# Expert layers for two batches at once on halves and quarters of the array, third layer transposed

### What does this kernel compute?

```
def _L0_ffn_ref(x, Wr, br, W1, b1, g1, be1, m1, v1, W2, b2, g2, be2, m2, v2, Wo, bo):
    feat = jnp.mean(x, axis=0)
    w = jax.nn.softmax(feat @ Wr + br, axis=-1)
    h = jnp.einsum('bfd,edh->bfeh', x, W1) + b1
    h = jax.nn.relu(_bn(h, g1, be1, m1, v1))
    h = jnp.einsum('bfeh,ehk->bfek', h, W2) + b2
    h = jax.nn.relu(_bn(h, g2, be2, m2, v2))
    y = jnp.einsum('bfeh,ehd->bfed', h, Wo) + bo
    return jnp.einsum('bfed,fe->bfd', y, w)
...
    h = h + _L0_attn_ref(_layernorm(h, axis=-1), ...)
    h = h + _L0_ffn_ref(_layernorm(h, axis=-1), ...)
```

### Which lines change?

Both batches of a half are handled in one step, so there are eight steps q instead of sixteen. `lnT` holds batch 0 in partitions 0 to 63 and batch 1 in 64 to 127. The first layer is two matmuls, each on 64 rows of the array and all 128 columns; for batch 1 the two experts of a pair stand in the other order. The second layer is four matmuls on the four 64x64 quarters. The third layer has the weights as the stationary side, on 64 columns of the array for each batch, and gives the output transposed (channels on partitions); ScalarE copies it out once a half (`turn`), TensorE transposes it back (`back`), and VectorE adds it to `htok` in two sums. Of the two batches' second-layer activations, one stays on ScalarE; the other is a scale and add on VectorE, with its maximum against zero taken in the product that follows. The router sums over the batches in one K = 128 matmul for each block of 128 tokens. The constants of three normalisations (12 columns) come from one chain of small VectorE operations instead of two chains of 4 columns, and the weights of the second layer need no zeroed tile. The order of the steps after the attention is written out.

```diff
...
-def cycle(g):
-
-    e, p = divmod(g, NPAIR)
-    return (*((("first", g + 1), ("relu", g + 1)) if g + 1 < LAST else ()), ("second", g), ("out", g), ("mix", g),
-            *((("third", g - 1),) if g else ()), *((("combine", e - 1),) if e and not p else ()))
-
-
-CHAIN = (
-    (("finish", 3, 0),), (("finish", 3, 1),), (("finish", 3, 2),), (("finish", 3, 3),), (("finish", 3, 4), ("norm", 2, 0)),
-    (("norm", 2, 1),), (("norm", 2, 2),), (("route", 1, 1), ("route", 1, 2), ("route", 1, 3)))
 EPILOGUE = (
-    ("weigh", 3, 6), ("weigh", 3, 7), ("kept", 3),
-    *(step for g in range(LAST) for step in (*cycle(g), *(CHAIN[g] if g < len(CHAIN) else ()))),
-    ("third", LAST - 1), ("combine", UNITS - 1))
+    ("weigh", 3, 6), ("weigh", 3, 7), ("kept", 3), ("first", 1), ("relu", 1), ("second", 0), ("out", 0), ("finish", 3, 0),
+    ("mix", 0), ("first", 2), ("relu", 2), ("finish", 3, 1), ("second", 1), ("out", 1), ("third", 0), ("finish", 3, 2),
+    ("mix", 1), ("first", 3), ("relu", 3), ("finish", 3, 3), ("second", 2), ("finish", 3, 4), ("norm", 2, 0), ("out", 2),
+    ("norm", 2, 1), ("third", 1), ("mix", 2), ("second", 3), ("out", 3), ("third", 2), ("norm", 2, 2), ("mix", 3),
+    ("first", 4), ("relu", 4), ("route", 1, 1), ("third", 3), ("second", 4), ("out", 4), ("turn", 0), ("first", 5),
+    ("relu", 5), ("second", 5), ("out", 5), ("route", 1, 2), ("back", 0), ("first", 6), ("relu", 6), ("route", 1, 3),
+    ("combine", 0), ("second", 6), ("out", 6), ("mix", 4), ("first", 7), ("relu", 7), ("third", 4), ("mix", 5),
+    ("second", 7), ("out", 7), ("third", 5), ("mix", 6), ("third", 6), ("mix", 7), ("third", 7), ("turn", 1),
+    ("back", 1), ("combine", 1))
...
-        w2bd = scan[:, 0:2, :].rearrange("p a (b t) -> p (a b) t", t=P)
-        fsc, fbi = sb("fsc", [P, 2, NPAIR]), sb("fbi", [P, 2, NPAIR])
+        w2p = scan[:, 0:2, :].rearrange("p a (b t) -> p (a b) t", t=P)
+        fsc, fbi = sb("fsc", [P, 3 * NPAIR]), sb("fbi", [P, 3 * NPAIR])
...
-        f1, f3 = ff[0:2], ff[6:6 + NPAIR]
-        f2 = (ff[2], ff[3], act_s[:, 0, :], act_s[:, 1, :])
-        wbc = ((ff[4], ff[5], ff[10], ff[11]), [sb(f"wbc1_{p}", [P, CT])[:] for p in range(NPAIR)])
+        f1, f2 = (ff[0:2], ff[2:4]), (ff[8:10], ff[10:12], (act_s[:, 0, :], act_s[:, 1, :]))
+        wbc = (ff[4:8], [sb(f"wbc1_{p}", [P, CT])[:] for p in range(NPAIR)])
+        yT = ctxs
...
-            sp.wait_ge(sem("w2_zero"), 1)
-            for e in range(2):
-                load("ld_f", w2bd[E * e:E * e + E, :, E * e:E * e + E], a["w2"][e])
+            sp.wait_ge(sem("states"), NQ * B)
+            load("ld_f", w2p.rearrange("p a t -> p (a t)"), a["w2"])
...
-                        t0 = b * T + c * CT
-                        af(lnT[0:E, t0:t0 + CT], bank[6 if j else m][0:E, :], ACT.Copy, "lnT")
+                        af(lnT[E * b:E * b + E, c * CT:(c + 1) * CT], bank[6 if j else m][0:E, :], ACT.Copy, "lnT")
...
@@ -597,28 +583,37 @@
                 elif k == 3:
                     for p in range(NPAIR):
                         act.wait_ge(sem("pe_wbc"), c * NPAIR + p + 1)
-                        af(wbc[c][p], bank[4 * c + p % 2], ACT.Copy, "wbc")
-
-            def first_activation(g):
-
-                p = g % NPAIR
-                if g == 0:
+                        af(wbc[c][p], bank[6 * c + p % 2], ACT.Copy, "wbc")
+
+            def first_activation(q):
+
+                p = q % NPAIR
+                if q == 0:
                     act.wait_ge(sem("fcols"), 1)
-                act.wait_ge(sem("pe_f1"), g + 1)
-                if g >= 2:
-                    act.wait_ge(sem("pe_f2"), g - 1)
-                af(f1[g % 2], bank[g % 2], ACT.Relu, "f1", scale=fsc[:, 0, p:p + 1], bias=fbi[:, 0, p:p + 1])
-
-            def second_activation(g):
-                p = g % NPAIR
-                act.wait_ge(sem("pe_f2"), g + 1)
-                if g >= 4:
-                    act.wait_ge(sem("f3"), g - 3)
-                af(f2[g % 4], bank[f2_bank(g)], ACT.Relu, "f2", scale=fsc[:, 1, p:p + 1], bias=fbi[:, 1, p:p + 1])
+                if q >= 2:
+                    act.wait_ge(sem("pe_f2"), q - 1)
+                for b in range(B):
+                    act.wait_ge(sem("pe_f1"), B * q + b + 1)
+                    i = 2 * b * NPAIR + p
+                    af(f1[q % 2][b], bank[b], ACT.Relu, "f1", scale=fsc[:, i:i + 1], bias=fbi[:, i:i + 1])
+
+            def second_activation(q):
+                i = NPAIR + q % NPAIR
+                act.wait_ge(sem("pe_f2"), q + 1)
+                if q >= 3:
+                    act.wait_ge(sem("pe_f3"), q - 2)
+                af(f2[q % 3][0], bank[2], ACT.Relu, "f2", scale=fsc[:, i:i + 1], bias=fbi[:, i:i + 1])
+
+            def turn(c):
+                act.wait_ge(sem("pe_f3"), NPAIR * (c + 1))
+                act.wait_ge(sem("pe_ctx"), UNITS)
+                if c:
+                    act.wait_ge(sem("pe_back"), c)
+                af(yT, bank[3], ACT.Copy, "yT")
...
-            for l, name in enumerate(("f1", "f2")):
-                o = SCOL[name][0]
-                fb, fg, fbe, fm, fv = (cols[:, o + NPAIR * j:o + NPAIR * (j + 1)] for j in range(5))
-                link(v.tensor_scalar(rv[:, 0:NPAIR], fv, EPS_BN, None, ALU.add))
-                rsqrt(rv[:, 0:NPAIR], NPAIR)
-                link(v.tensor_tensor(fsc[:, l, :], fg, rs[:, 0:NPAIR], ALU.mult))
-                link(v.tensor_tensor(fbi[:, l, :], fb, fm, ALU.subtract))
-                link(v.tensor_tensor(fbi[:, l, :], fbi[:, l, :], fsc[:, l, :], ALU.mult))
-                link(v.tensor_tensor(fbi[:, l, :], fbi[:, l, :], fbe, ALU.add))
+            o, m = SCOL["norms"][0], 3 * NPAIR
+            fb, fg, fbe, fm, fv = (cols[:, o + m * j:o + m * (j + 1)] for j in range(5))
+            link(v.tensor_scalar(rv[:], fv, EPS_BN, None, ALU.add))
+            rsqrt(rv[:], m)
+            link(v.tensor_tensor(fsc[:], fg, rs[:], ALU.mult))
+            link(v.tensor_tensor(fbi[:], fb, fm, ALU.subtract))
+            link(v.tensor_tensor(fbi[:], fbi[:], fsc[:], ALU.mult))
+            link(v.tensor_tensor(fbi[:], fbi[:], fbe, ALU.add))
...
-            def combine(e):
-
-                u = EXPERT_UNITS[e]
-                dve.wait_ge(sem("pe_f3"), NPAIR * (e + 1))
-                v.tensor_tensor(fin[:, u * TC:(u + 1) * TC, :], htok[:, u * TC:(u + 1) * TC, :],
-                                bank[3][:, 0:TC * E].rearrange("p (n e) -> p n e", n=TC), ALU.add
-                                ).then_inc(sem("fin"), 1)
-
-            def mix(g):
-
-                e, p = divmod(g, NPAIR)
-                dve.wait_ge(sem("wbc"), NPAIR * (e // B) + p + 1)
-                dve.wait_ge(sem("f2"), g + 1)
-                if e:
-                    dve.wait_ge(sem("pe_f3"), g - NPAIR + 1)
-                v.tensor_tensor(f3[p], f2[g % 4], wbc[e // B][p], ALU.mult).then_inc(sem("f3"), 1)
+            def second_activation(q):
+                i = NPAIR + q % NPAIR
+                dve.wait_ge(sem("pe_f2"), q + 1)
+                if q >= 3:
+                    dve.wait_ge(sem("pe_f3"), q - 2)
+                v.tensor_scalar(f2[q % 3][1], bank[4], fsc[:, i:i + 1], fbi[:, i:i + 1], ALU.mult, ALU.add
+                                ).then_inc(sem("f2_pre"), 1)
+
+            def mix(q):
+
+                dve.wait_ge(sem("wbc"), q + 1)
+                dve.wait_ge(sem("f2"), q + 1)
+                dve.wait_ge(sem("f2_pre"), q + 1)
+                w = wbc[q // NPAIR][q % NPAIR]
+                x, y = f2[q % 3]
+                v.tensor_tensor(x, x, w, ALU.mult).then_inc(sem("f3"), 1)
+                v.scalar_tensor_tensor(y, y, 0.0, w, ALU.max, ALU.mult).then_inc(sem("f3"), 1)
+
+            def combine(c):
+
+                dve.wait_ge(sem("pe_back"), c + 1)
+                y = bank[5].rearrange("p (n b e) -> p n b e", n=TC, b=B)
+                for b in range(B):
+                    at = slice((b * NC + c) * TC, (b * NC + c + 1) * TC)
+                    v.tensor_tensor(fin[:, at, :], htok[:, at, :], y[:, :, b, :], ALU.add).then_inc(sem("fin"), 1)
 
             steps = {"windows": windows, "tail": tail, "setup": setup, "maxima": region_max, "finish": finish,
...
-                        o, t0 = bank[4 * c + 2][:, n * NE:(n + 1) * NE], c * CT + n * P
-                        mm(o, lnT[:, t0:t0 + P], c64("wr", P), start=True, stop=False)
-                        last = mm(o, lnT[:, T + t0:T + t0 + P], c64("wr", P), start=False, stop=True)
+                        t0 = c * CT + n * P
+                        last = mm(bank[4 * c + 2][:, n * NE:(n + 1) * NE], lnT[:, t0:t0 + P], c64("wr", P), start=True, stop=True)
                     last.then_inc(sem("pe_r"), 1)
...
                     pe.wait_ge(sem("wTb"), c + 1)
-                    pe.wait_ge(sem("ld_f"), 16 * 3)
+                    pe.wait_ge(sem("ld_f"), 16 * 2)
+                    if c:
+                        pe.wait_ge(sem("wT"), c + 1)
                     for p in range(NPAIR):
```

(145 more changed lines are left out.)

### Where does the old version spend its time?

One profiled execution on the slowest core, in us unless ns is written; L12 is line 12 of the kernel. 1 busy time (PEld: TensorE's weight loads), 2 busy tenths in 40 slices (PEclk: granted clock), 3 DMA queues, 4 the chain that ended last, 5 costly groups with the idle time before them and its releaser, 6 DMA issues.

```text
span 428.4 us, 4954 instructions
## 1 busy us (share of the span) xinstructions
PE 313.1 (73%) x1741; PEld 159.8 (37%) x1741; DVE 234.9 (55%) x689; ACT 176.9 (41%) x288; POOL 78.6 (18%) x87
## 2 busy tenths in 40 slices
PE   3041737649297248496699999999888879986996
PEld 3030213524144243262133434334343442654564
DVE  3587143894771766869856856866831230253121
ACT  0001423026266004143256665575476644444452
POOL 7777777740000110000120000000000000000000
PEclk9999955669669759588579999999999987998799
DMA  5711111110019993019973000000000000000000
GB/s 137 146 28 28 25 28 26 25 18 0 1 71 207 162 224 50 1 50 245 180 200 51 0 2 2 1 2 2 0 2 1 2 0 0 2 13 2 12 13 14
DMA packets 25497, 21.08 MB, mean 49 GB/s; under 512 B 4840, under 2 KB 21564, under 8 KB 25404
## 3 DMA queue, kind: packets, MB, share of 16 engines
q1 hardware_dynamic: 23424, 18.65, 20.9%
q0 software_dynamic: 2048, 2.10, 2.7%
HBM read 12.36 MB, written 8.39 MB: 48 GB/s over the span
## 4 chain that ended last, share of the span: by engine, by line
PE 56%; DVE 21%; POOL 7%; ACT 7%; issue 6%; DMA 1%; SPq 0%; DVEq 0%; ACTq 0%
PE ps L1201 8%; POOL prob L429 7%; PE ps L1235 7%; PE ps L1177 5%; PE ps L1318 3%; PE ps L1334 3%; PE ps L1343 3%; PE ps L1004 3%; PE ps L1113 3%; PE ps L1216 2%; PE ps L1207 2%; ACT bias L451 2%; PE ps L1095 2%; PE ps L1051 2%; PE ps L1138 2%
## 5 line engine op out<-in xcount | busy, mean ns | idle before, releaser
L451 ACT ACTIVATE prob<-ps 128x512 f32<-128x512 f32 x128 | 72.5, 595 | 43.1 <-PE ps L1201 37.9
L429 POOL DMA_INDIRECT prob<-in_table,idx x64 | 64.0, 1000 | 20.1 <-issue 19.2
L886 DVE TENSOR_REDUCE mx<-ps 128x1 f32<-128x96 f32 (+6 forms) x56 | 36.6, 654 | 31.5 <-PE ps L1177 31.4
L1201 PE MATMUL ps<-qst,kst 102*128 102x512 bf16 (+9 forms) x232 | 49.9, 295 | 1.2 <-ACT prob L451 0.7
L1177 PE MATMUL ps<-kst,qst 96*128 96x512 bf16 x128 | 43.7, 430 | 7.3 <-DVE mx L892 7.3
L888 DVE TENSOR_REDUCE mx<-ps 128x1 f32<-128x864 f32 (+6 forms) x56 | 36.3, 648 | 1.1 <-PE ps L1177 1.1
L1235 PE MATMUL ps<-prob,vt 128*32 128x512 f32 x256 | 35.6, 631 | 0.0
L451 ACT ACTIVATE bias<-ps,fbi,fsc 128x512 f32<-128x512 f32 x24 | 18.5, 777 | 22.5 <-PE ps L1318 21.1
L451 ACT ACT_TABLE_LOAD x9 | 11.5, 1283 | 37.7 <-DVE sc L727 37.6
L440 POOL COPY bias<-pend 64x1024 f32<-64x1024 f32 x4 | 4.2, 1038 | 122.7 <-DMA skewed<-bias 95.6
L1201 PEld LDWEIGHTS ps<-qst,kst 102*128 102x128 bf16 (+2 forms) x232 | 17.5, 99 | 18.3 <-ACT prob L451 10.3
(11 more groups left out here) (217 smaller groups left out, 508.8 us busy)
## 6 DMA issues: line engine op xcount, KB each, us to landing
skewed<-bias SPq DMA_DIRECT2D x4, 1536.0 KB, 11.6
bias<-skewed SPq DMA_DIRECT2D x8, 512.0 KB, 7.8
query_key_parts<-part SPq DMA_DIRECT2D x6, 256.0 KB, 2.0
qst<-query_key_parts SPq DMA_DIRECT2D x12, 128.0 KB, 5.7
kst<-query_key_parts SPq DMA_DIRECT2D x12, 128.0 KB, 6.2
prob<-in_table,idx POOLq DMA_INDIRECT x64, 2.4
w<-in_w SPq DMA_DIRECT2D x1, 576.0 KB, 13.8
bias<-in_x SPq DMA_DIRECT2D x1, 544.0 KB
```

Of the source, the lines that this page charges most:

```text
L429: pool.indirect_dma_start(emb[:, n, k, :], None, a["table"], bass.IndirectOffsetOnAxis(ap=idx[:, k, n:n + 1].bitcast(U32), axis=0)).then_i ...
L451: nc.scalar.activation(out, in_, func, **kw).then_inc(sem(done), 1)
L886: v.tensor_reduce(mx[:, b, n, h, 0:1], s1024[:, 0:lo], AX.X, ALU.max)
L1201: return mm(o[:, q0 - t0:q1 - t0], kst[0:rows_, b, h, k * P:(k + 1) * P], qst[0:rows_, b, h, q0:q1], start=start, stop=True, skip_group_ch ...
```

### What were the times without the change?

| | before |
|---|---|
| median of 3 runs | 436.18 us |
| profiled execution, its own time | 429.99 us |
| its span in the profile | 428.4 us |
| TensorE busy (PE) | 313.1 us, 73% |
| VectorE busy (DVE) | 234.9 us, 55% |
| ScalarE busy (ACT) | 176.9 us, 41% |
| mean granted TensorE clock | 0.856 |

### What was predicted before the run?

TensorE was taken to bound the last 70 us. Savings of 8 us before the last normalised input and 17 us behind it, 25 us in all, led to a forecast of 410 us, range 402 to 418.

### Faster or slower?

New time over old: 0.9576, so faster.

| | before | after |
|---|---|---|
| median | 435.43 us (4 runs, 433.91 to 436.59) | 415.27 us (4 runs, 410.22 to 416.70) |
| ratio, 95% interval | | 0.9576 (0.9521 to 0.9631) |
| profiled execution, its span | 429.99 us, 428.4 us | 415.32 us, 413.4 us |
| first expert matmul, last normalised input, last sum | 355.95, 387.15, 425.72 us | 360.32, 384.49, 410.70 us |
| the stretch of expert layers | 69.8 us | 50.4 us |

What follows compares the result with a forecast made beforehand.

Steps and rivals of the forecast that it cites:

- TensorE bounds the expert layers: Last 70 us: sixteen steps' matmuls share one in-order queue, over 3.4 us busy a step; ScalarE and VectorE have room.
- The loop of 3 us: Each merged step: first layer, two activations, first layer again limit it to about 3 us, eight steps 24 us.
- Halves and quarters run side by side, each layer at about one full pass: Expert layers: matmuls on separate array parts overlap, so TensorE wants about 3 us a step for both batches.
- 8 us saved before the last normalised input: First stretch of expert layers: half the layer work between chain links moves that input from 387.2 to an estimated 379 us.
- 17 us saved behind the last normalised input, 21 us left: From last normalised input to last sum: 38.5 us before, 21 us forecast, a saving of 17 us.
- four steps at 3 us: After the last normalised input: the four remaining merged steps, forecast at 12 us of the 21.
- 7 for the second half's router: After the last normalised input: the routing, forecast at about 7 us of the 21.
- 2 for the end: Kernel end: the extra evacuation, transposes and two sums, forecast at about 2 us of the 21.
- The shorter chain of normalisation constants is small: Normalisation constants: dropping some was called small beside the 25 us saving; no size of its own given.
- The way to slower: the halves run one after another, 441 us: Expert layers: eight full-length matmuls a step, nearly 7 us, 55 us for eight; slower by over 1% had chance 0.03.

### Why the prediction came out nearly right

The forecast was 410 us (402 to 418) and clearly faster; the kernel takes 415.27 us. The main cause: TensorE, which bounds the expert layers, has less and cheaper work there, because one array pass now serves both batches and the third layer is transposed. Its busy time in these layers falls from 63.2 to 40.0 us and they take 50.4 instead of 69.8 us. Two steps back take this apart. With the three layers put back on full-array passes, one after another, TensorE had 16.7 us more work and the layers took 63.1 us (kernel 423.44 us): side-by-side work is 12.7 us. With the third layer's old form put back as well they took 78.5 us (kernel 440.51 us): the transposed third layer is 15.4 us, much of it clock, 31 us at half level against 4. Merging the batches and the new order alone thus left the layers 8.7 us longer than the 69.8 of before, with 31 us at half level against 11; 20 us more at half level can cost up to 10 us of TensorE's time and so account for that. This is one profile of each kernel.

- **TensorE bounds the expert layers.** Right. It was busy in 63.2 of 69.8 us before; ScalarE had room then (30.3 us busy) and has it still: with the activation that had gone to VectorE back on ScalarE the kernel took 411.36 us and the layers 49.5. The loop of 3 us that was to pace each step (first layer, two activations, first layer again) does not: in the second half the first layers start 4.1, 4.7 and 5.5 us apart.
- **Halves and quarters run side by side, each layer at about one full pass.** Right as a mechanism, and a little more than a pass: 1.02 us for both batches against 0.86 for one full pass of one batch. The weight loads no longer run ahead: before, a second layer's weights were loaded 0.43 us ahead of its matmul (409.11 and 409.54 us); now the load queue stands idle for 0.8 us between tiled layers and its loads start together with the next layer's first matmul (both at 403.05 us). The Trainium skill, TensorEngine Tiling (Array Packing), section Tiling Modes, states that a switch of tiling mode drains TensorE. The trace agrees with it as far as it shows a load that starts only when the layer before has run, at each change from 64x128 to 64x64 to 128x64; whether the change of mode is the reason was not tested.
- **8 us saved before the last normalised input.** It was 7.0 (31.2 to 24.2 us), counted from the first expert matmul; the input itself landed 2.7 us earlier (387.2 to 384.5), as that execution began these layers 4.4 us later.
- **17 us saved behind the last normalised input, 21 us left.** This is the term that was mis-sized: 26.2 us are left, so 12.4 are saved, and with the 1 us above these are the 5.6 us by which the forecast saving was too large. The sum had four steps at 3 us, 7 for the second half's router and 2 for the end. The end measured 2.1 us, from the third layers' last matmul at 408.6 us to the last sum; steps and router took 24.1 instead of 19. Of them 15.2 us pass before the first product of the second half, and 8.9 us behind it, where all four steps' products (about 1.3 us each on VectorE) and the last third layers stand. Leaving the second router out altogether gave back only 3.4 us (2.4 against a run at full clock), and sending each first layer ahead of the second layer before it gave nothing (26.4 us). The trace shows one holder that neither edit touched: the first product comes behind the third step's second-layer activation in the written order. VectorE stood idle for 4.8 us before that activation, while the first broadcast weights of the router were out at about 396.5 us; with the router left out the first product still started 12.8 us after the input. That an earlier product would end the kernel sooner is not shown. A dip of the clock to half level from about 397.8 us, 1.3 us after a wait of 1.5 us, is in the 26.2 too: the first layer at 398.9 us took 2.08 us instead of 1.13, and the dip 1.6 us of TensorE time in all. Where the clock stayed up (both activations on ScalarE) this part took 25.2 us.
- **The shorter chain of normalisation constants is small.** It was nothing. VectorE reaches its first large product 2.7 us earlier (31.9 instead of 34.6 us), and at 52 us it waits for the gathers in both kernels, so the lead is gone:

```profile
52.16 1.22 DVE L723 TENSOR_TENSOR prod<-prob,ps 128x1024 f32<-128x1024 f32 x1 [9.26 <-DMA prob<-in_table,idx]
```

```profile
51.96 1.22 DVE L717 TENSOR_TENSOR prod<-prob,ps 128x1024 f32<-128x1024 f32 x1 [11.79 <-DMA prob<-in_table,idx]
```

- **The way to slower: the halves run one after another, 441 us.** The condition did not come true: two halves or four quarters took 1.02 us. What it would have cost is not measured. With full passes in all layers the kernel took 423 us, but that is two passes in the second layer where the scenario has four; sixteen more at 0.86 us would be up to 14 us, an estimate of 437 us.

What the prediction did not see is what the transposed third layer does. It priced this layer by TensorE's work alone, as one pass of three in a step. With the old third layer put back alone, the kernel took 438.99 us, 1.3% more than the kernel before, and in its profiled execution, the longest of eleven (443.52 us), the expert layers took 80.3 us, 66 of them at the half clock level against 10 in the changed kernel. The two parts of the change do not add up: side-by-side work pays 12.7 us with the transposed third layer, and with the old one between nothing and some 4 us (438.99 us against 440.51 with full passes, 1.3% and 2.3% above the kernel before). That the clock stays up is part of the gain of the new form; why it falls with the old one is not settled. One fall came in the middle of 6 us of short matmuls after 15 us without a pause. With the bias matmuls left out of those rows the kernel took 424.01 us; the clock fell after a wait of 2.8 us, as in the changed kernel, but came back only after some 24 us instead of 3.6. The kernel before runs the same short matmuls at full level for most of the time (a granted share of 0.94 and 0.91 in the two parts).

In the profiled executions the expert layers begin 4.4 us later after than before. The kernels of the experiments share that front and begin at 354.5 to 358.7 us, so this looks like spread between executions, not an effect of the change; the granted clock from 120 to 180 us was 0.70 in the changed kernel's and 0.76 in the one before. It offset part of the layers' gain: 19.4 us less there gave 15.0 us in the two spans, while the medians are 20.2 us apart.

### What carries over to other kernels?

Where a matmul fills half of the array's rows or columns and a second independent one exists, start them on the two halves: here both took 1.02 us where one full pass took 0.86 and two took 1.71 or more. Price a chain from the input to the first step that can use it and from there to the end; the work behind that last gate counts in full, however short the steps ahead of it are. In a written-out order, look for work that waits behind another step though its inputs are there. When a part is put back for a test, read the granted clock of the stretch before the time: with the old third layer back, the work put back was some 12 to 13 us of TensorE time, and the layers took 29.9 us more, with 56 us more at half level.

### What did the runs show of the hardware?

- The granted clock fell to 1.2 GHz while TensorE was busy without a pause (at 373.8 us after 15 us of work, in the kernel with the old third layer put back) and stayed there until about 414 us, with TensorE busy in 24.3 of the 25 us from 375 to 400 us. In the changed kernel it fell after a wait of 2.8 us at 380.9 us and was back at 384.5 us. A high busy share did not keep the clock up in the first of these two.
- Four 64x64 quarters cost as much as two 128x64 halves, 1.02 us a layer with 512 columns in float32; neither the number of matmuls nor the eight records they leave show in the time.
